# GpSimd's share of the low halves of the split weights is given to VectorE

## Chip, core and metric

One core of a Trainium2 chip. The metric is the time on the device of one execution of the kernel, in microseconds (us); lower is better. TensorE (PE in the profile) does the matmuls, VectorE (DVE), ScalarE (ACT) and GpSimd (POOL) the rest, and SyncE (SP) issues most DMAs.

## What is computed

A layer on 96 nodes with 1024 features, in float32. `xn` is the layer norm of `x`:

```
q, k, v    = xn @ wq.T + bq, ...                 # graph attention, 16 heads of 64
q2, k2, v2 = q @ wiq.T + biq, ...
attn       = softmax(q2 @ k2.T / 8 + mask)       # mask from 3072 typed edges
gnn        = (attn @ v2) @ wo.T + bo
y          = linear_attention(LN(xn)*g1+be1; mq, mk, mv) @ ow + outb     # kf, qf = elu + 1
x1         = xn + y
mix        = x1 + gelu(LN(x1)*g2+be2 @ w1 + b1) @ w2 + b2
x          = x + gnn + mix
out        = x + int8_matmul(quantised LN(x), quantised rhs)
```

Eleven weights of 1024x1024, w1 and w2, and `rhs` (1024x1024) are read once: 45 chunks of 1 MB and 4 of `rhs`.

## The kernel before

**The weights' ring.** SyncE loads the weights in the order q, mk, mq, mv, k, q2, k2, v, ow, v2, w12, wo, four chunks each (w12 one), into a ring of five slots. A slot is loaded again when TensorE has counted `chunk_done` for the chunk in it (L237). TensorE goes through the weights in the same order.

**Two kinds of products.** q, mq, k, q2, k2 and v are made by `project_T` (L851), with the weight as the stationary operand in plain float32. mk, mv, ow, v2 and wo are the *split* weights: a chunk has two *units* of 128x1024, 40 units in all, numbered 0 to 39 (mk 0 to 7, mv 8 to 15, ow 16 to 23, v2 24 to 31, wo 32 to 39). For each, ScalarE writes a rounded *high half* `w_hi` (L363) and counts `w_high`; then another engine writes the *low half* `w_lo` = unit - high half, a 128x1024 subtraction with both inputs in SBUF. TensorE multiplies with three products per half row (L867 high, L868 low, L869 high by the low part of the activations). Both halves lie in six buffers, used in turn; a high half may be written when TensorE is done with the unit six before.

**Who makes the low halves.** The tuple `POOL_UNITS` (1, 3, 5, 7, 8, 10, 12, 14, 16, 17, 18, 22, 24, 27, 30, 33) gives 16 units to GpSimd (L273, semaphore `w_low_pool`), the other 24 to VectorE (L509, 25 instructions, since unit 39 is made in two pieces; semaphore `w_low_dve`). `low_count` works out what TensorE waits for in `unit_ready`.

**VectorE's order by hand.** Around mk: units 0 to 3, eight duplicate counts of the edge list (L587, from PSUM), units 4 to 7, eight more, the mk bias and features, eight more. TensorE's `keys` products feed these counts and in turn wait for the eight before. Around mv: units 8 to 13, the attention mask (L612 to L639, small 96x96 operations), the mq features (L523), units 14 and 15. Then the quantisation of the four column blocks of `rhs` (L649 to L665) between parts of the linear attention; then the softmax in four groups, `shift_scores` (L707 to L713) and `normalise` (L721 to L725); units 18 to 21; copies of the turned probabilities (L736); 22 to 26; x1's sum (L743); 27 to 29; layer norm 2; 30 and 31; its affine step (L497, L500); 32 and 33; the copy of v2's rows (L752); 34; the parts of the attention's output; 35 to 39.

**GpSimd's order.** Small constants; the low half of the activations (L278); the low halves of mk and mv; when the edge product is done (`edge_ps`), the DMAs of the first two blocks of `rhs` (L282, L284); four all-reduces (L288); the low part of y (L296); three bias rows by DMA (L302); low halves of units 16 to 18; xn + out bias (L306); the low part of v (L308); units 22 and 24 ...; and three adds that gather the residual `base_rows` (L311, L314, L318) between the last units.

Of the kernel before, what the change touches and what calls it, by code (L numbers as in the profile page):

```python
# [27 lines left out]
ALU = mybir.AluOpType  # L28
# [32 lines left out]
UNIT0 = {w: KT * i for i, w in enumerate(SPLIT)}  # L61
UNITS = KT * len(SPLIT)
PART_BUFS = 6
PIECE_UNITS = 5

POOL_UNITS = (1, 3, 5, 7, 8, 10, 12, 14, 16, 17, 18, 22, 24, 27, 30, 33)
HEAD_WARM = 12
TAIL_WARM = 24
FIRST = {}
# [13 lines left out]
def build(nc, x, weights, rhs, cols, row_vectors, edge_cols, edge_rows, etw, out):  # L83
    assert CHUNKS % RING == 0
    with ExitStack() as ctx:
        sems = {}

        def ev(name):

            if name not in sems:  # L90
                sems[name] = ctx.enter_context(nc.semaphore(name))
            return sems[name]
# [6 lines left out]
        w_hi = sb("w_hi", [P, PART_BUFS, D], F32R)  # L99
        w_lo = sb("w_lo", [P, PART_BUFS, D], F32R)  # L100
# [91 lines left out]
        def unit(u):  # L192

            return slot(SPLIT[u // KT], (u % KT) // 2)[:, (u % 2) * D:(u % 2 + 1) * D]

        def unit_cols(u):

            return (slice(0, D),) if u < UNITS - 1 else (slice(0, QUARTER), slice(QUARTER, D))

        def low_count(u):  # L200

            return sum((i in POOL_UNITS) == (u in POOL_UNITS) for i in range(u + 1))

        def chunk_count(w, q):

            return FIRST[w] + q + 1
# [42 lines left out]
        @block.gpsimd  # L249
        def _(pool):  # L250
            pool.memset(ident[:, :], 0.0).then_inc(ev("zeros"), 1)
            pool.memset(identb[:, :], 0.0).then_inc(ev("zeros"), 1)
            pool.memset(upper[:, :], 1.0).then_inc(ev("zeros"), 1)
            pool.wait_ge(ev("zeros"), 3)
            pool.affine_select(out=ident[:, :], in_=ident[:, :], compare_op=ALU.not_equal, fill=1.0, base=0,
                               pattern=[[-1, P]], channel_multiplier=1).then_inc(ev("ident"), 1)
            pool.affine_select(out=identb[:, :], in_=identb[:, :], compare_op=ALU.not_equal, fill=1.0, base=0,
                               pattern=[[-1, P]], channel_multiplier=1).then_inc(ev("identb"), 1)

            pool.affine_select(out=upper[:, :], in_=upper[:, :], compare_op=ALU.is_ge, fill=0.0, base=-1,  # L260
                               pattern=[[1, P]], channel_multiplier=-1).then_inc(ev("upper"), 1)
            pool.iota(node_iota[:, :], [[1, N]], base=0, channel_multiplier=0,
                      allow_small_or_imprecise_dtypes=True).then_inc(ev("node_iota"), 1)
            pool.iota(digit_exp[:, :], [[DIGIT, EC]], base=DIGIT0, channel_multiplier=0).then_inc(ev("digit_exp"), 1)
            pool.wait_ge(ev("edge_cols_loaded"), 16)
            pool.tensor_copy(edge_f[:, :, :], edge_i[:, :, :]).then_inc(ev("edge_f"), 1)

            def low_weights(u0, u1):

                for u in range(u0, u1):  # L270
                    if u in POOL_UNITS:
                        pool.wait_ge(ev("w_high"), u + 1)
                        pool.tensor_tensor(w_lo[:, u % PART_BUFS, :], unit(u), w_hi[:, u % PART_BUFS, :], ALU.subtract)\  # L273
                            .then_inc(ev("w_low_pool"), 1)


            pool.wait_ge(ev("ln_high"), 1)
            pool.tensor_tensor(ln_parts[:, :, 1, 0:N], lnT[:, :, :], ln_parts[:, :, 0, 0:N], ALU.subtract)\  # L278
                .then_inc(ev("ln_low"), 1)
            low_weights(0, UNIT0["ow"])  # L280
            pool.wait_ge(ev("edge_ps"), 1)
            pool.dma_start(rhs_stage[:, 0, :], rhs[0]).then_inc(ev("rhs_full0"), 16)  # L282
            pool.wait_ge(ev("kf_rows"), 2)
            pool.dma_start(rhs_stage[:, 1, :], rhs[1]).then_inc(ev("rhs_full1"), 16)  # L284

            for c in range(4):
                pool.wait_ge(ev("rhs_pmax"), c + 1)
                pool.partition_all_reduce(ramax[:, c % 2, :], ramax[:, c % 2, :], P,  # L288
                                          bass.bass_isa.ReduceOp.max).then_inc(ev("rhs_amax"), 1)
                if c == 1:  # L290
                    for i in range(2):
                        pool.wait_ge(ev("rhs_rounded"), i + 1)
                        pool.dma_start(rhs_stage[:, i, :], rhs[2 + i]).then_inc(ev(f"rhs_full{i}"), 16)

            pool.wait_ge(ev("y_high"), 1)
            pool.tensor_tensor(y_parts[:, :, 1, 0:N], yT[:, :, :], y_parts[:, :, 0, 0:N], ALU.subtract)\  # L296
                .then_inc(ev("y_low"), 1)

            u0, u1, u2 = (UNIT0[w] for w in ("ow", "v2", "wo"))
            pool.wait_ge(ev("rhs_rounded"), 4)  # L300
            for i, dst in enumerate((bo_rows, b2_rows, outb_rows)):
                pool.dma_start(dst, row_vectors[2 + i]).then_inc(ev("row_vectors_loaded"), 16)  # L302
            low_weights(u0, u0 + 4)
            pool.wait_ge(ev("row_vectors_loaded"), 48)
            pool.wait_ge(ev("ln_done"), 2)
            pool.tensor_tensor(xn_rows[:, :], xn_rows[:, :], outb_rows, ALU.add).then_inc(ev("xn_outb"), 1)  # L306
            pool.wait_ge(ev("v_high"), 1)
            pool.tensor_tensor(v_parts[:, :, 1, 0:N], vT[:, :, :], v_parts[:, :, 0, 0:N], ALU.subtract)\  # L308
                .then_inc(ev("v_low"), 1)
            low_weights(u0 + 4, u1 + 4)  # L310
            pool.tensor_tensor(base_rows[:, :], x_rows[:, :], bo_rows, ALU.add).then_inc(ev("base"), 1)  # L311
            low_weights(u1 + 4, u1 + 7)
            pool.wait_ge(ev("base"), 1)
            pool.tensor_tensor(base_rows[:, :], base_rows[:, :], b2_rows, ALU.add).then_inc(ev("base"), 1)  # L314
            low_weights(u1 + 7, u2 + 2)
            pool.wait_ge(ev("base"), 2)
            pool.wait_ge(ev("y1_rows"), 2)
            pool.tensor_tensor(base_rows[:, :], base_rows[:, :], y1_rows[:, :], ALU.add).then_inc(ev("base"), 1)  # L318

            for c in range(2):  # L320
                cs = slice(c * QUARTER, (c + 1) * QUARTER)
                pool.wait_ge(ev("ffn"), c + 1)
                pool.tensor_tensor(x1_rows[:, cs], x1_rows[:, cs], xl_rows[:, cs], ALU.add).then_inc(ev("out_ready_pool"), 1)
# [143 lines left out]
        def _(dve):  # L467
            V = nc.vector
# [34 lines left out]
            def low_weights(u0, u1):  # L503

                for u in range(u0, u1):
                    if u not in POOL_UNITS:
                        for i, cs in enumerate(unit_cols(u)):
                            dve.wait_ge(ev("w_high"), u + 1 + i)
                            V.tensor_tensor(w_lo[:, u % PART_BUFS, cs], unit(u)[:, cs], w_hi[:, u % PART_BUFS, cs],  # L509
                                            ALU.subtract).then_inc(ev("w_low_dve"), 1)  # L510

            def rows_plus_bias(w, banks, bias, dst, name):

# [201 lines left out]
            def normalise(g):  # L715
                hs = group_heads(g)
                pg = probs[:, hs[0]:hs[-1] + 1:2, :]
                sm = ssum[:, 4 * g:4 * g + 4]
                rs = rsum[:, 4 * g:4 * g + 4]
                dve.wait_ge(ev("probs_exp"), g + 1)  # L720
                V.tensor_reduce(sm, pg, AX.X, ALU.add).then_inc(ev("ssum"), 1)  # L721
                dve.wait_ge(ev("ssum"), g + 1)
                V.reciprocal(rs, sm).then_inc(ev("rsum"), 1)
                dve.wait_ge(ev("rsum"), g + 1)
                V.tensor_tensor(pg, pg, spread(rs, N), ALU.mult).then_inc(ev("probs"), 1)  # L725

            shift_scores(0)
            for g in range(1, 4):
                shift_scores(g)
                normalise(g - 1)  # L730
            normalise(3)
            low_weights(18, 22)
            for g in (0, 2):
                hs = group_heads(g)
                dve.wait_ge(ev("probs_tr"), g + 1)
# [100 lines left out]
        def _(pe):  # L836
# [32 lines left out]
                return T.matmul(out, parts[:, k, 1, :], w_high, start=False, stop=last, skip_group_check=True)  # L869

            def unit_ready(u):
                pe.wait_ge(ev("w_low_pool" if u in POOL_UNITS else "w_low_dve"), low_count(u))

            def project_rows(w, parts, banks, q):

# [181 lines left out]
            for i in range(len(PIECES)):  # L1057
                for u in range(UNITS - PIECE_UNITS, UNITS):
                    if i == 0:
                        unit_ready(u)  # L1060
                    if i == 1 and u == UNITS - 1:
                        pe.wait_ge(ev("w_low_dve"), low_count(u) + 1)
                    ins = wo_products(i, u)
                ins.then_inc(ev("wo_ps"), 1)

# [71 lines left out]
```

## Time and profile before

| | |
|---|---|
| three runs | 209.45, 218.75, 220.46 us (median 218.75) |
| span of the profiled execution | 209.3 us |
| PE, DVE, ACT, POOL busy | 185.9, 175.7, 91.1, 80.1 us |
| low halves on VectorE / GpSimd | 25 / 16 instructions |
| DMA | 54.45 MB |

The profile is of one execution, by the hardware profiler. Its page has the busy time of each engine, the span in 40 slices, the chain of work that ended last, and the costliest groups of instructions. A group is a line, an engine and an operation with its tiles: how often, busy time in us, mean in ns of one, and the idle time of the engine before them with what ended it. In the views in order of time a row has its start and its length in us, and in brackets the idle time of the engine before it and what ended this. A length takes in the time in which a started instruction is blocked. Matmuls overlap in the records, so that a row's length on PE is more than what it costs.

### The profile page before, as it was taken

The page shows a single profiled execution, that of the slowest core. Times are in us where ns is not written, and L with a number is a line of the kernel's source. Part 1 is how long each engine was busy: PE and PEld are TensorE (multiplying, and loading weights), DVE is VectorE, ACT ScalarE, POOL GpSimd, SP SyncE. Part 2 cuts the span into 40 slices and gives each one's busy share as a digit, 9 for nine tenths or more (in the row PEclk, how much of TensorE's full clock was granted, in tenths as well). Part 3 has the DMA queues.
Part 4 walks back from the last instruction along what each step waited for, and adds up shares of the span by engine and source line. Part 5 has one row for each costly group of instructions (what it writes and reads, how often), then busy time and mean ns, then how long its engine had stood idle before and what let it go on. Part 6 is the DMA issues. An engine that isn't in the chain of part 4 may idle for free.

```text
span 209.3 us, 3463 instructions
## 1 busy us (share of the span) xinstructions
PE 185.9 (89%) x1366; PEld 167.4 (80%) x1366; DVE 175.7 (84%) x240; ACT 91.1 (44%) x136; POOL 80.1 (38%) x49
## 2 busy tenths in 40 slices
PE   7899988999994999999999949996987676699994
PEld 7799956899883999999999949995855454689763
DVE  3789899697896739999949996899899999787874
ACT  2395880227801010166411189526994075174000
POOL 3004894008990030202122006990799949000002
PEclk9999999999999999999999995799999999589999
DMA  5999889978799994884999991988678756000002
GB/s 163 415 424 409 271 338 326 371 271 299 238 349 424 423 418 146 282 304 146 398 424 326 315 349 67 274 335 313 229 274 280 266 194 236 28 3 0 0 0 78
DMA packets 8594, 54.45 MB, mean 260 GB/s; under 512 B 1346, under 2 KB 1730, under 8 KB 2306
## 3 DMA queue, kind: packets, MB, share of 16 engines
q1 hardware_dynamic: 7296, 48.02, 62.6%
q0 software_dynamic: 912, 5.37, 6.9%
q10 hardware_dynamic: 372, 0.85, 1.3%
q8 instruction: 11, 0.18, 0.3%
q14 instruction: 3, 0.02, 0.0%
HBM read 53.85 MB, written 0.39 MB: 259 GB/s over the span
## 4 chain that ended last, share of the span: by engine, by line
DVE 43%; PE 26%; DMA 15%; ACT 7%; issue 6%; SPq 1%; ACTq 0%; DVEq 0%
DVE w_lo L509 13%; DMA ring<-weights 10%; PE bank L851 9%; DMA rhs_stage<-rhs 5%; DVE rhs_stage L662 4%; DVE ramax L649 3%; DVE rinv L660 3%; ACT w_hi L363 3%; DVE kvz L725 3%; PE bank L867 3%; PE bank L868 2%; PE bank L869 2%; PE bank L1068 2%; DVE rhs_stage L665 2%; ACT rhs_stage L369 2%
## 5 line engine op out<-in xcount | busy, mean ns | idle before, releaser
L273 POOL TENSOR_TENSOR w_lo<-ring,w_hi 128x1024 fp32r<-128x1024 f32 x16 | 48.8, 3072 | 19.8 <-ACT w_hi L363 19.7
L509 DVE TENSOR_TENSOR w_lo<-ring,w_hi 128x1024 fp32r<-128x1024 f32 (+2 forms) x25 | 47.9, 1948 | 3.4 <-ACT w_hi L363 3.4
L851 PE MATMUL bank<-xnT,ring 128*128 128x96 f32 x384 | 47.3, 287 | 0.4 <-DMA ring<-weights 0.4
L851 PEld LDWEIGHTS bank<-xnT,ring 128*128 128x128 f32 x384 | 46.5, 203 | 1.2 <-issue 0.6
L363 ACT ACTIVATE w_hi<-ring 128x1024 fp32r<-128x1024 f32 (+2 forms) x41 | 40.5, 1030 | 8.1 <-DMA ring<-weights 4.7
L867 PE MATMUL bank<-w_hi,y_parts 128*128 128x512 f32 x48 | 19.7, 411 | 6.8 <-DVE w_lo L509 6.2
L867 PE MATMUL bank<-w_hi,v_parts 128*128 128x256 f32 (+1 forms) x48 | 16.0, 334 | 3.7 <-DVE w_lo L509 3.4
L868 PE MATMUL bank<-w_lo,y_parts 128*128 128x512 f32 x48 | 18.8, 392 | 0.0
L869 PE MATMUL bank<-w_hi,y_parts 128*128 128x512 f32 x48 | 18.8, 391 | 0.0
L649 DVE TENSOR_REDUCE ramax<-rhs_stage 128x256 f32<-128x2048 f32 x4 | 14.8, 3706 | 4.6 <-DMA rhs_stage<-rhs 4.6
L867 PEld LDWEIGHTS bank<-w_hi,y_parts 128*128 128x128 f32 x48 | 9.0, 188 | 10.9 <-DVE w_lo L509 8.1
L288 POOL PARTITION_ALL_REDUCE ramax<-ramax x4 | 4.9, 1215 | 32.8 <-DVE ramax L649 32.8
L868 PE MATMUL bank<-w_lo,v_parts 128*128 128x256 f32 (+1 forms) x48 | 15.3, 320 | 0.0
L869 PE MATMUL bank<-w_hi,v_parts 128*128 128x256 f32 (+1 forms) x48 | 15.3, 319 | 0.0
L851 PEld LDWEIGHTS bank<-lnT,ring 128*128 128x128 f32 x128 | 14.6, 192 | 0.5 <-issue 0.4
L851 PE MATMUL bank<-lnT,ring 128*128 128x96 f32 x128 | 14.9, 276 | 0.0
L851 PE MATMUL bank<-qT,ring 128*128 128x96 f32 x128 | 14.6, 275 | 0.0
L851 PE MATMUL bank<-kT,ring 128*128 128x96 f32 x128 | 14.5, 275 | 0.0
L851 PEld LDWEIGHTS bank<-qT,ring 128*128 128x128 f32 x128 | 14.5, 192 | 0.0
L851 PEld LDWEIGHTS bank<-kT,ring 128*128 128x128 f32 x128 | 14.4, 192 | 0.0
L867 PEld LDWEIGHTS bank<-w_hi,v_parts 128*128 128x128 f32 x48 | 9.2, 191 | 5.9 <-DVE w_lo L509 4.6
L369 ACT ACTIVATE rhs_stage<-rhs_stage 128x2048 f32<-128x2048 f32 x4 | 7.6, 1911 | 13.6 <-DVE rhs_stage L665 13.6
(188 smaller groups left out, 300.9 us busy)
## 6 DMA issues: line engine op xcount, KB each, us to landing
ring<-weights SPq DMA_DIRECT2D x45, 1024.0 KB, 6.9
rhs_stage<-rhs POOLq DMA_DIRECT2D x4, 1024.0 KB, 9.5
rhs_stage<-row_vectors POOLq DMA_DIRECT2D x3, 384.0 KB, 4.6
x_rows<-x_in SPq DMA_DIRECT2D x1, 384.0 KB, 3.4
rhs_stage<-row_vectors ACTq DMA_DIRECT2D x1, 384.0 KB, 8.7
rscale<-row_vectors ACTq DMA_DIRECT2D x1, 384.0 KB, 5.8
out_rows<-xn_rows SPq DMA_DIRECT2D x4, 96.0 KB, 1.7
cols_sb<-cols SPq DMA_DIRECT2D x1, 44.5 KB, 3.9
```

What stands on the lines that cost most here:

```text
L273: pool.tensor_tensor(w_lo[:, u % PART_BUFS, :], unit(u), w_hi[:, u % PART_BUFS, :], ALU.subtract)\
L363: A.activation(w_hi[:, u % PART_BUFS, cs], unit(u)[:, cs], ACT.Copy).then_inc(ev("w_high"), 1)
L369: A.activation(st, st, ACT.Copy, bias=ROUND).then_inc(ev("rhs_magic"), 1)
L509: V.tensor_tensor(w_lo[:, u % PART_BUFS, cs], unit(u)[:, cs], w_hi[:, u % PART_BUFS, cs], ALU.subtract).then_inc(ev("w_low_dve"), 1)
L649: V.tensor_reduce(ramax[:, c % 2, :], rhs_stage[:, c % 2, :].rearrange("p (k n) -> p n k", k=KT), AX.X, ALU.max, apply_absolute_value=True ...
L660: V.reciprocal(rinv[:, c % 2, :], sc).then_inc(ev("rhs_inv"), 1)
L662: V.tensor_tensor(st, st, rinv[:, c % 2, :].unsqueeze(1).to_broadcast([P, KT, 256]), ALU.mult)\
L725: V.tensor_tensor(pg, pg, spread(rs, N), ALU.mult).then_inc(ev("probs"), 1)
L851: ins = T.matmul(tiles(banks[j // TPB])[:, j % TPB, :], slot(w, q)[:, ((j % 2) * KT + k) * P:((j % 2) * KT + k + 1) * P], src[:, k, :], st ...
L867: T.matmul(out, parts[:, k, 0, :], w_high, start=first, stop=False, skip_group_check=True)
L868: T.matmul(out, parts[:, k, 0, :], w_low, start=False, stop=False, skip_group_check=True)
L869: return T.matmul(out, parts[:, k, 1, :], w_high, start=False, stop=last, skip_group_check=True)
```

## The change

VectorE makes all 40 low halves. `POOL_UNITS`, `low_count` and GpSimd's `low_weights` with its five calls are gone; the two semaphores are one, `w_low`, and `unit_ready` waits for u + 1. VectorE's calls stand where they were and now take every unit of their range; units 16, 17 and 18, which were GpSimd's or at the head of `low_weights(18, 22)`, are made between the softmax groups.

```diff
-POOL_UNITS = (1, 3, 5, 7, 8, 10, 12, 14, 16, 17, 18, 22, 24, 27, 30, 33)
...
@@ GpSimd
-            def low_weights(u0, u1):
-
-                for u in range(u0, u1):
-                    if u in POOL_UNITS:
-                        pool.wait_ge(ev("w_high"), u + 1)
-                        pool.tensor_tensor(w_lo[:, u % PART_BUFS, :], unit(u), w_hi[:, u % PART_BUFS, :], ALU.subtract)\
-                            .then_inc(ev("w_low_pool"), 1)
...
-            low_weights(0, UNIT0["ow"])
             pool.wait_ge(ev("edge_ps"), 1)
             pool.dma_start(rhs_stage[:, 0, :], rhs[0]).then_inc(ev("rhs_full0"), 16)
...
-            low_weights(u0, u0 + 4)
...
-            low_weights(u0 + 4, u1 + 4)
             pool.tensor_tensor(base_rows[:, :], x_rows[:, :], bo_rows, ALU.add).then_inc(ev("base"), 1)
-            low_weights(u1 + 4, u1 + 7)
             pool.wait_ge(ev("base"), 1)
             pool.tensor_tensor(base_rows[:, :], base_rows[:, :], b2_rows, ALU.add).then_inc(ev("base"), 1)
-            low_weights(u1 + 7, u2 + 2)
...
@@ VectorE
                 for u in range(u0, u1):
-                    if u not in POOL_UNITS:
-                        for i, cs in enumerate(unit_cols(u)):
-                            dve.wait_ge(ev("w_high"), u + 1 + i)
-                            V.tensor_tensor(w_lo[:, u % PART_BUFS, cs], unit(u)[:, cs], w_hi[:, u % PART_BUFS, cs],
-                                            ALU.subtract).then_inc(ev("w_low_dve"), 1)
+                    for i, cs in enumerate(unit_cols(u)):
+                        dve.wait_ge(ev("w_high"), u + 1 + i)
+                        V.tensor_tensor(w_lo[:, u % PART_BUFS, cs], unit(u)[:, cs], w_hi[:, u % PART_BUFS, cs],
+                                        ALU.subtract).then_inc(ev("w_low"), 1)
...
             for g in range(1, 4):
                 shift_scores(g)
                 normalise(g - 1)
+                low_weights(15 + g, 16 + g)
             normalise(3)
-            low_weights(18, 22)
+            low_weights(19, 22)
...
@@ TensorE
             def unit_ready(u):
-                pe.wait_ge(ev("w_low_pool" if u in POOL_UNITS else "w_low_dve"), low_count(u))
+                pe.wait_ge(ev("w_low"), u + 1)
```

## Rows read from the trace of the kernel before

**Rows 1.** Busy time by engine, and GB/s of the DMAs in 40 slices (page).

```profile
PE 185.9 (89%) x1366; PEld 167.4 (80%) x1366; DVE 175.7 (84%) x240; ACT 91.1 (44%) x136; POOL 80.1 (38%) x49
...
GB/s 163 415 424 409 271 338 326 371 271 299 238 349 424 423 418 146 282 304 146 398 424 326 315 349 67 274 335 313 229 274 280 266 194 236 28 3 0 0 0 78
```

**Rows 2.** Waits grouped: who waited for whom, us in total, times, longest.

```profile
PE bank L867 <- DVE w_lo L509: 9.6, 7, 2.8
```

**Rows 3.** The page's groups of instructions: the low halves on both engines.

```profile
L273 POOL TENSOR_TENSOR w_lo<-ring,w_hi 128x1024 fp32r<-128x1024 f32 x16 | 48.8, 3072 | 19.8 <-ACT w_hi L363 19.7
L509 DVE TENSOR_TENSOR w_lo<-ring,w_hi 128x1024 fp32r<-128x1024 f32 (+2 forms) x25 | 47.9, 1948 | 3.4 <-ACT w_hi L363 3.4
```

**Rows 4.** GpSimd's low halves by source line: ns min/median/max.

```profile
L273 POOL TENSOR_TENSOR w_lo<-ring,w_hi x16: 2348/3330/4545, 21.6 to 172.7; 128x1024 fp32r<-128x1024 f32 x16
```

**Rows 5.** Both engines in order of time, 145 to 155 us.

```profile
145.43 2.35 DVE L509 TENSOR_TENSOR w_lo<-ring,w_hi 128x1024 fp32r<-128x1024 f32 x2
...
149.76 3.29 POOL L273 TENSOR_TENSOR w_lo<-ring,w_hi 128x1024 fp32r<-128x1024 f32 x1
...
151.63 2.49 DVE L509 TENSOR_TENSOR w_lo<-ring,w_hi 128x1024 fp32r<-128x1024 f32 x1
```

**Rows 6.** In order of time, mk: VectorE, then TensorE.

```profile
21.34 1.21 DVE L509 TENSOR_TENSOR w_lo<-ring,w_hi 128x1024 fp32r<-128x1024 f32 x1
...
28.88 6.00 DVE L509 TENSOR_TENSOR w_lo<-ring,w_hi 128x1024 fp32r<-128x1024 f32 x2
...
31.61 0.50 PE L867 MATMUL bank<-w_hi,y_parts 128*128 128x512 f32 x1 [1.25 <-DVE w_lo L509]
...
34.93 0.50 PE L867 MATMUL bank<-w_hi,y_parts 128*128 128x512 f32 x1 [0.33 <-DVE w_lo L509]
```

**Rows 7.** In order of time, mv: VectorE, then TensorE.

```profile
48.98 1.21 DVE L509 TENSOR_TENSOR w_lo<-ring,w_hi 128x1024 fp32r<-128x1024 f32 x1
...
56.93 2.24 DVE L614 TENSOR_SCALAR kT<-ident 96x96 f32<-96x96 f32 x1
...
64.71 0.55 DVE L523 TENSOR_SCALAR negT<-mqT 128x768 f32<-128x768 f32 x1
...
50.26 3.78 PE L851 MATMUL bank<-lnT,ring 128*128 128x96 f32 x32
...
66.44 0.50 PE L867 MATMUL bank<-w_hi,y_parts 128*128 128x512 f32 x1 [2.80 <-DVE w_lo L509]
```

**Rows 8.** In order of time: GpSimd's first rhs load, VectorE, TensorE.

```profile
61.41 0.74 POOL L282 DMA_DIRECT2D rhs_stage<-rhs  x1
...
78.75 0.17 DVE L671 COPY z_sb<-bank 128x8 f32<-128x8 f32 x1 [3.56 <-PE bank L956]
...
124.44 2.31 PE L987 MATMUL bank<-negT,mqT 64*96 64x96 f32 x32 [2.77 <-ACT negT L342]
```

**Rows 9.** VectorE's groups from 131.29 to 170.27 us.

```profile
L509 DVE TENSOR_TENSOR w_lo<-ring,w_hi 128x1024 fp32r<-128x1024 f32 x9 | 20.3, 2288 | 1.0 <-ACT w_hi L363 1.0
L725 DVE TENSOR_TENSOR kvz<-kvz,rsum 96x384 f32<-96x384 f32 x4 | 7.0, 1759 | 0.1
...
L713 DVE TENSOR_TENSOR kvz<-kvz,smax 96x384 f32<-96x384 f32 x2 | 2.1, 1048 | 0.1
```

**Rows 10.** DMA issues: count, KB each, median us to landing (page).

```profile
ring<-weights SPq DMA_DIRECT2D x45, 1024.0 KB, 6.9
rhs_stage<-rhs POOLq DMA_DIRECT2D x4, 1024.0 KB, 9.5
```

**Rows 11.** In order of time, v2's end: VectorE, then TensorE.

```profile
175.44 3.37 DVE L509 TENSOR_TENSOR w_lo<-ring,w_hi 128x1024 fp32r<-128x1024 f32 x1
...
179.51 2.83 PE L1033 MATMUL bank<-late 96*64 96x96 f32 x32 [1.91 <-issue]
```

**Rows 12.** Stretches: busy us of PE, PEld, DVE, ACT, POOL; granted clock; DMA.

```profile
125.00:130.00 5.00, 5.00 (x44) 4.83 (x41) 3.83 (x7) 4.87 (x4) 2.56 (x3) 0.63 0.28 107
...
180.00:185.00 5.00, 5.00 (x39) 4.04 (x35) 3.02 (x6) 2.59 (x7) 0.00 (x0) 0.57 0.00 0
```

More of the change, by code:

```diff
@@ L198, in unit_cols @@
             return (slice(0, D),) if u < UNITS - 1 else (slice(0, QUARTER), slice(QUARTER, D))
-        def low_count(u):
-            return sum((i in POOL_UNITS) == (u in POOL_UNITS) for i in range(u + 1))
         def chunk_count(w, q):
@@ L297, in _ @@
                 .then_inc(ev("y_low"), 1)
-            u0, u1, u2 = (UNIT0[w] for w in ("ow", "v2", "wo"))
             pool.wait_ge(ev("rhs_rounded"), 4)
@@ L1061, in _ @@
                     if i == 1 and u == UNITS - 1:
-                        pe.wait_ge(ev("w_low_dve"), low_count(u) + 1)
+                        pe.wait_ge(ev("w_low"), u + 2)
                     ins = wo_products(i, u)
```

## Prediction

> **What bounds the kernel now.** I read the busy line of the page first: PE is busy for 89% of the span, VectorE for 84%, GpSimd for 38% [rows 1]. VectorE is nearly as full as TensorE, and the change gives it more work, so the first question is what its time is made of. The waits, grouped, say that VectorE already holds TensorE up: 9.6 us in 7 waits go to low halves that VectorE makes [rows 2]. The groups of the page then show something odd. A low half is the same instruction on both engines, 128x1024 with two inputs in SBUF; GpSimd's 16 take 3.07 us each in the mean, VectorE's 25 take 1.95 [rows 3], yet GpSimd's fastest takes 2.35 [rows 4] and two of VectorE's in a row, with GpSimd idle, take 2.35 together, 1.15 to 1.2 each [rows 5]. The view in order of time explains it. GpSimd's instruction at 149.76 ends at 153.05; VectorE's, which starts at 151.63, ends only at 154.12, about 1.1 us after GpSimd is done [rows 5]. So where both read SBUF with two inputs they take turns, and each waits for the whole of the other's instruction. One turn of both costs about 3.4 us for two units, or 1.7 a unit; VectorE alone makes one in 1.15. The other victims are VectorE's own short operations: L614, a 96x96 operation, takes 2.24 us while GpSimd makes low halves [rows 7], and one of the four L725 multiplications takes so long that their mean is 1.76 us [rows 9].
>
> **The change, part by part.**
>
> *Removed and added work.* GpSimd loses 16 instructions; VectorE gains 16 x 1.15 = 18.4 us, and loses the waits for GpSimd's low halves. ScalarE's high halves, the weights' DMAs and the matmuls stay as they are. The semaphore merge costs nothing: one wait instead of one. I go through the stretches in which TensorE needs units.
>
> *mk (units 0 to 7).* VectorE's first low half starts at 21.34 [rows 6]. TensorE waits 1.25 us at 31.61 for unit 4 and 0.33 at 34.93 for unit 6. VectorE makes these two in 6.00 us from 28.88, blocked both times [rows 6]. After, it makes units 0 to 3 one behind another from 21.34, 4.6 us in all, so its eight duplicate counts still start near 26 and end near 29. Units 4 to 7 follow at 1.15 us each: 30.2, 31.4, 32.5, 33.7. Their high halves are made by ScalarE while the duplicates are counted. TensorE takes about 1.4 us a unit (below), so each is in time. Saved: 1.25 + 0.33 = 1.6 us.
>
> *mv (units 8 to 15).* TensorE starts at 50.26 + 3.6 = 53.8, and at 63.64 = 66.44 - 2.80 it has done seven units (1.4 each) and waits 2.80 us for unit 15. VectorE makes it last, behind the mask of the attention: L614, 2.24 us, and its neighbour of the same form are blocked. L523, of 128x768, takes 0.55 [rows 7]; for an eighth of that I estimate 0.25. So about 4 us of the stretch from 56.93 to 64.71 is blocking [rows 7]. After, all counted 1.6 us earlier: first low half at 47.4, six units with about 1 us of waiting for high halves to 55.3, mask in 7.8 - 4 = 3.8 us to 59.1, 0.5 for the mq features, units 14 and 15 done at 60.8 and 61.9. TensorE wants unit 14 at 53.8 - 1.6 + 8.4 = 60.6 and unit 15 at 62.0. Saved: 2.8 us, bounded by 1.8 (my steps 1 us late) and 2.8, since the wait is gone then.
>
> *What is moved.* GpSimd now reaches the issue of the first two rhs loads without its eight low halves before them: not at 61.41 [rows 8] but once the edge product is done, near 50.2 - 1.6 = 48.6 [rows 7]. They share the queues with mv's last chunks and k's first. A weight chunk lands 6.9 us after issue in the median, an rhs load 9.5 [rows 10]. VectorE's long rhs chain does not gain from the earlier load: before its second part it waits 3.56 us for a product of TensorE at 78.75 [rows 8], so it moves with TensorE. So does the wait of 2.77 us at 124.44 before the scores, which hangs on that chain [rows 8]: it stays. Nothing gained or lost from 68 to 125 beyond the shift.
>
> *Scores, ow, v2 (units 16 to 31).* GpSimd makes 16, 17 and 18 while VectorE does the softmax, and VectorE is blocked nearly throughout. From 131.29, its first softmax sum, to 170.19, its first low half behind the second layer norm, VectorE has 38.9 us. Its nine low halves there (the ninth is the one at the end) take 20.3 us where 9 x 1.21 = 10.9 would do. L725 and L713 work on 96x384: from 1024 elements in 1.21 I estimate 0.55 for one, so L725's 7.0 should be 2.2 and L713's 2.1 should be 1.1. And 1.0 is a wait for a high half [rows 9]. Unblocked work is thus 38.9 - 9.4 - 4.8 - 1.0 - 1.0 = 22.7 us. The change adds six units (16, 17, 18, 22, 24, 27): 22.7 + 6 x 1.15 = 29.6, ending at 160.9 by the clock of before. But GpSimd keeps five instructions of the same kind here: one residual add, the low half of v and three base adds. At 2.35 us for four and 1.8 for the smaller they can block VectorE for 11.2 us. Now that GpSimd has nothing else to do, two of the base adds run early, at units 21 to 24, right where VectorE makes low halves without a pause. Bounds: 0 and 11.2. I take 9.4, close to the upper end, since VectorE has few instructions here that read PSUM or one input and are not blocked. End: 170.3, where it is now 170.19. Gain 0, between -1.9 and +9 (TensorE's own fourteen units at 1.4 and its transposes, from 140.5, end near 161).
>
> *w1 to probabilities times v.* TensorE waits for the affine step before w1, and then 1.91 us at 179.51; the second wait ends when VectorE has copied v2's rows, behind unit 32, whose low half takes 3.37 us from 175.44 because of GpSimd's last base add [rows 11]. After, GpSimd is silent: units 30, 31, the affine step without its blocked last part, then units 32 and 33 in 2.3 us and the copy 0.7. The affine step ends 0.5 earlier, the copy about 1.5. Saved 1.5 in all, bounded by 0.5 and 2.5.
>
> *The clock.* From 180 to 185 the granted clock is 0.57 of full, so about 4.3 us run at the lower of the two levels, 1.2 GHz, behind those two waits [rows 12]. At most half of that, 2.1 us, comes back if the shorter waits keep it up. I count nothing.
>
> **A rule beside the rows.** The rows show a blocked VectorE instruction that ends a full own length after GpSimd's [rows 5]. The Trainium skill, page "SBUF — State Buffer", section "Who interferes with whom", has the port as a lock held for the whole instruction, given to whoever issues first; by it each of GpSimd's five remaining instructions could hold VectorE in full, which would make the sum about 2 us worse than mine. That is the rival B below, priced from rows.
>
> **Sum.** The profiled execution has a span of 209.3 us, which goes with the lowest run, 209.45; the median of the three shown is 218.75, since two runs are at 218.75 and 220.46. 209.45 - 1.6 - 2.8 - 0 - 1.5 = 203.5 us (-2.8%).
>
> **Rivals.** A, *more than forecast*: GpSimd's five instructions meet VectorE's PSUM reads and pauses. For it: one base add now lies beside the statistics of the layer norm and blocks nothing. Against it: it runs earlier afterwards. With half of the blocking gone (5 us) and the clock kept up (2): 196.5.
> B, *no change to speak of*: VectorE is the bound from 131 to 172, all 11.2 us are paid, and mv saves only 1.8: 203.5 + 1.9 + 1.0 = 206.4 (-1.5%).
> C, *slower*: the two rhs loads meet mv's chunks. Two loads of a megabyte at the 424 GB/s of the fullest slices [rows 1] are 5 us of all queues. If they come ahead of the chunk of units 14 and 15, its high halves are late; it decides once that chunk lands later than some 10 us after issue, against 6.9 now. Then 5 us go back and more, and a TensorE idle for that long may draw lower clock as after the wait of 2.77 us: 0.63 of full from 125 to 130, 1.9 us lost there [rows 12], and about as much again behind it. 203.5 + 5 + 3.7 = 212.2. Against it: nine low halves and the mask lie between landing and need.
> D, *the upper group*: whatever puts two of the three runs 9.3 us higher does so with the median of the changed kernel: 203.5 + 9.3 = 212.8, still 2.7% under the 218.75 that it compares with. The profile of one execution can't say what it is.
>
> **How the numbers follow.** Forecast 0.40, A 0.17, B 0.18, C 0.07, D 0.18. The predicted time is the likeliest, 203.5; its own range is 201 to 205.2. Leaving out half of A and a part of C and D gives 197 to 213. Faster by over 2% (about what a measurement of this kernel can tell from no change): the forecast, A, and D, less the edge of the forecast near -2%: 0.70. Within 2%: B and that edge, 0.21. Slower: C and a little unknown, 0.09.
>
> **What would show it.** Low halves (then one group of 41): mean near 1.4 us, not 1.95, those with GpSimd idle at 1.2. L614 back to some 0.25. No wait of TensorE for low halves before 70 us, and unit 15's first product at 62.0, not 66.44. The rhs loads issued near 49. The wait before the scores still 2.8 us, ending near 120. VectorE's first low half behind the second layer norm, now at 170.19, at about 165.9 (forecast), under 162 (A) or over 167.5 (B). The prediction is wrong if VectorE's low halves are no faster without GpSimd, or if TensorE waits for high halves in mv.

## The result, and the profile after

The changed kernel takes 201.92 us in the median of its runs (199.04 to 205.77), the kernel before 218.48 (209.45 to 220.46). The ratio is 0.950, with a 95% interval of 0.936 to 0.965. It leaves out runs of either kernel that lie over 1.5% above its fastest, which is why it is not the ratio of the medians.

The profiled execution of the changed kernel has a span of 204.0 us, against 209.3. Its page:

```profile
PE 186.2 (91%) x1366; PEld 169.0 (83%) x1366; DVE 169.5 (83%) x256; ACT 90.6 (44%) x136; POOL 35.9 (18%) x33
...
L488 DVE TENSOR_TENSOR w_lo<-ring,w_hi 128x1024 fp32r<-128x1024 f32 (+2 forms) x41 | 53.8, 1364 | 0.0
```

These answer to [rows 1, 3]. VectorE has 16 instructions more, and is busy for 169.5 us where it was busy for 175.7. Its 25 low halves took 47.9 us; all 41 now take 53.8. Sixteen more instructions cost 5.9 us of its time, and its other operations became shorter by more than that.

The waits, grouped, answer to [rows 2]:

```profile
PE bank L847 <- DVE w_lo L488: 5.4, 5, 1.8
```

In order of time, the rows of the changed kernel that answer to [rows 6, 7, 8]:

```profile
26.02 4.62 DVE L488 TENSOR_TENSOR w_lo<-ring,w_hi 128x1024 fp32r<-128x1024 f32 x4
...
51.72 6.89 DVE L488 TENSOR_TENSOR w_lo<-ring,w_hi 128x1024 fp32r<-128x1024 f32 x6
...
58.70 0.20 DVE L593 TENSOR_SCALAR kT<-ident 96x96 f32<-96x96 f32 x1
...
53.48 0.74 POOL L267 DMA_DIRECT2D rhs_stage<-rhs  x1 [29.80 <-PE bank L913]
...
68.44 7.36 PE L831 MATMUL bank<-xnT,ring 128*128 128x96 f32 x64 [0.72 <-DMA ring<-weights]
...
124.77 2.94 PE L967 MATMUL bank<-negT,mqT 64*96 64x96 f32 x32 [2.52 <-ACT negT L322]
```

The reader is to see three things. Low halves come at 4.62 / 4 = 1.15 us each, whole groups of them without a gap. The 96x96 operation of the mask (L614 before, L593 now) is back from 2.24 to 0.20 us. And TensorE has no wait for a low half between mk and the scores; its one wait there, but for the one right before the scores, is 0.72 us for k's first chunk.

**Where the time went.** One table of anchors says more than the total. Each column is the time between two rows of the trace: TensorE's first split product (mk), its first product of the scores, the transposes of the second layer norm, the probabilities' product (pv), VectorE's first sum of x1, and the end.

| us | to mk | mk to scores | scores to transposes | transposes to pv | pv to x1 | x1 to end |
|---|---|---|---|---|---|---|
| before | 24.07 | 100.37 | 45.89 | 9.18 | 11.93 | 17.86 |
| changed | 28.74 | 96.03 | 44.43 | 7.30 | 9.65 | 17.85 |
| difference | +4.67 | -4.34 | -1.46 | -1.88 | -2.28 | -0.01 |

The sum is -5.3, the difference of the spans. The first column has nothing to do with the change: over the thirteen traced executions of this document it goes from 24.07 to 28.74 us, whichever engine makes the low halves. In this execution TensorE waited 1.64 us for q's first chunk, and the clock then fell to 1.2 GHz:

```profile
9.88 7.00 PE L831 MATMUL bank<-xnT,ring 128*128 128x96 f32 x32 [1.64 <-DMA ring<-weights]
...
10.00:15.00 5.00, 5.00 (x24) 5.00 (x25) 2.22 (x9) 4.95 (x5) 0.00 (x0) 0.50 1.02 429
```

(The second row is one of stretches: busy us of PE, PEld, DVE, ACT and POOL, then the granted clock, the DMA share and GB/s.) Without this column the change is worth 10.0 us in this pair of executions.

The last columns before the end, in order of time and in stretches; they answer to [rows 11, 12]:

```profile
173.59 2.02 PE L1005 MATMUL bank<-lnT,ring 128*128 128x96 f32 x16 [0.22 <-DVE lnT L480]
...
176.50 1.54 PE L1013 MATMUL bank<-late 96*64 96x96 f32 x32 [0.89 <-issue]
...
175.00:180.00 5.00, 4.11 (x48) 3.46 (x47) 4.21 (x7) 3.00 (x8) 0.00 (x0) 1.00 0.49 197
180.00:185.00 5.00, 5.00 (x44) 5.00 (x43) 5.00 (x6) 4.61 (x6) 0.00 (x0) 1.00 0.01 3
```

The waits are 0.22 and 0.89 us, and the granted clock stays at full behind them, where it was 0.57 before. The same 32 products of pv take 1.54 us instead of 2.83.

### The profile page after: what moved, and what is told of

The parts are those of the page before. It is cut to its first block, busy times and chain, and to the rows that moved or that the text cites. A ratio compares the mean times of both kernels' runs of the same rounds, so it can differ in the third digit from the quotient of the medians.

```text
span 204.0 us, 3463 instructions
## 1 busy us (share of the span) xinstructions
PE 186.2 (91%) x1366; PEld 169.0 (83%) x1366; DVE 169.5 (83%) x256; ACT 90.6 (44%) x136; POOL 35.9 (18%) x33
## 4 chain that ended last, share of the span: by engine, by line
PE 41%; DVE 36%; DMA 14%; ACT 4%; issue 3%; SPq 1%; ACTq 0%
PE bank L831 19%; DVE w_lo L488 12%; DMA ring<-weights 9%; DMA rhs_stage<-rhs 5%; DVE rhs_stage L641 5%; PE bank L847 4%; PE bank L849 4%; PE bank L848 4%; DVE ramax L628 4%; DVE rinv L639 3%; PE bank L1048 3%; DVE rhs_stage L644 2%; ACT rhs_stage L349 2%; PE bank L1061 1%; DVE kvz L704 1%
## 5 line engine op out<-in xcount | busy, mean ns | idle before, releaser
L488 DVE TENSOR_TENSOR w_lo<-ring,w_hi 128x1024 fp32r<-128x1024 f32 (+2 forms) x41 | 53.8, 1364 | 0.0
L831 PE MATMUL bank<-xnT,ring 128*128 128x96 f32 x384 | 49.9, 296 | 2.4 <-DMA ring<-weights 2.4
L831 PEld LDWEIGHTS bank<-xnT,ring 128*128 128x128 f32 x384 | 49.0, 212 | 3.5 <-issue 3.5
L322 ACT ACTIVATE kT<-bank,cols_sb 128x96 f32<-128x96 f32 x8 | 2.1, 340 | 21.9 <-PE bank L831 21.9
```

The lines of the kernel that those rows point to most:

```text
L831: ins = T.matmul(tiles(banks[j // TPB])[:, j % TPB, :], slot(w, q)[:, ((j % 2) * KT + k) * P:((j % 2) * KT + k + 1) * P], src[:, k, :], st ...
```

## The experiments

The theory: two instructions, one of VectorE and one of GpSimd, that both read two inputs in SBUF exclude each other for their whole length. The first rival: GpSimd's units were simply late, and TensorE waited for them. The trace before speaks against it already, with 1.0 us of such waits beside the 9.6 us for VectorE's units [rows 2]:

```profile
PE bank L867 <- POOL w_lo L273: 1.0, 2, 0.6
```

A second question came up with the table: how much of the gain is the clock.

### GpSimd reads as before, but for nothing

```diff
             pool.wait_ge(ev("w_high"), u + 1)
-            pool.tensor_tensor(w_lo[:, u % PART_BUFS, :], unit(u), w_hi[:, u % PART_BUFS, :], ALU.subtract)
+            pool.tensor_tensor(spare, cols, cols, ALU.subtract)     # 128x1024, cols repeated by its access pattern
```

(against the kernel before, on top of the change, and shortened; `spare` is memory that is free at that time, and GpSimd waits for each of these instructions before it goes on)

> The changed kernel, but GpSimd does, at the places and behind the waits of its old low halves, 16 subtractions of 128x1024 with both inputs in SBUF whose result nobody uses. VectorE still makes all 40 low halves and TensorE waits for nothing of GpSimd's. Theory (each engine's instruction with two SBUF inputs blocks the other's for its whole length): VectorE's low halves go from a mean near 1.36 us back to about 2 us or more, L614's counterpart back to over 2 us, and the time to 209 us or more, since VectorE now has all the work and all the blocking. Rival (the gain is that TensorE no longer waits for GpSimd's late low halves, or that the order is better): the time stays within 2 us of the changed kernel's 199 to 201 of its lower runs.

226.39 us in the median (222.71 to 227.29), beside 214.36 for the kernel before on that chip (seven runs, 212.57 to 219.38 but for one of 364.17). It is the slowest of all. The low halves and half of the instructions added (the other eight write elsewhere, with a mean of 2514 ns), from its page:

```profile
L509 DVE TENSOR_TENSOR w_lo<-ring,w_hi 128x1024 fp32r<-128x1024 f32 (+2 forms) x41 | 69.2, 1737 | 0.2 <-ACT w_hi L364 0.2
L274 POOL TENSOR_TENSOR rhs_q<-cols_sb 128x1024 f32<-128x1024 f32 x8 | 22.5, 2815 | 21.0 <-ACT w_hi L364 20.4
```

Nothing uses what the added instructions write, and no wait of TensorE's is for GpSimd; still the changed kernel loses 24 us. So the work's mere presence on GpSimd costs it, and the first rival falls. One part of the expectation missed: the mean of a low half is 1.74 us, not 2, and the mask's small operation stays at 0.19 us, since GpSimd's reads and VectorE's mask no longer fell together.

### GpSimd writes, and reads nothing

```diff
-            pool.tensor_tensor(spare, cols, cols, ALU.subtract)
+            pool.iota(spare, [[1, D]], base=0, channel_multiplier=0)     # twice at each place
```

> The same, but each of the 16 places has two iotas of 128x1024 on GpSimd, which write SBUF and read nothing, about as long together as one subtraction. Theory (it is the reads that collide): VectorE's low halves stay near 1.36 us in the mean and the time within 2 us of the changed kernel, 199 to 203. Rival (any work of GpSimd in SBUF holds VectorE up): low halves near 2 us and a time as in the run with subtractions, 209 or more. The VectorE instructions that could be held up even so are the ones with one input and one output in SBUF, such as the two small ones of the mask.

202.6 us (200.39 to 205.05), ratio to the kernel before 0.945 (0.935 to 0.954), where the changed kernel has 0.950. The same two groups:

```profile
L509 DVE TENSOR_TENSOR w_lo<-ring,w_hi 128x1024 fp32r<-128x1024 f32 (+2 forms) x41 | 53.7, 1364 | 0.0
L274 POOL IOTA rhs_q<- 128x1024 f32 x16 | 15.8, 987 | 22.3 <-ACT w_hi L364 21.5
```

The low halves have the mean of the changed kernel to the nanosecond, 1364, with 32 instructions of 0.99 us on GpSimd among them. For instructions with two inputs it is the reads that exclude each other. Writes are not free for every instruction, though. In the mask, operations of 0.27 us with one tensor in SBUF in and one out took 0.87 and 0.73 us beside two iotas:

```profile
58.17 2.04 POOL L274 IOTA rhs_q<- 128x1024 f32 x2 [2.76 <-ACT w_hi L364]
...
58.35 0.87 DVE L635 TENSOR_SCALAR kT<-kT,wmask 96x96 f32<-96x96 f32 x1
```

(With the iotas ahead of them GpSimd's residual adds came later: the stretch from the scores to the transposes is 42.20 us, the one to pv 9.46, with a wait of 3.04 us, and the one from pv to x1 11.28, at a lower clock. The total is the same by that exchange.)

This is what the Trainium skill says on the page "SBUF — State Buffer", section "Who interferes with whom", of a VectorE instruction with two SBUF inputs: it contends with a GpSimd instruction that reads SBUF, not with one that only writes it. These two runs agree.

### The change in two parts

```diff
 # GpSimd keeps its units of mk and mv
-POOL_UNITS = (1, 3, 5, 7, 8, 10, 12, 14, 16, 17, 18, 22, 24, 27, 30, 33)
+POOL_UNITS = (1, 3, 5, 7, 8, 10, 12, 14)
 # or those of ow, v2 and wo
+POOL_UNITS = (16, 17, 18, 22, 24, 27, 30, 33)
```

(the first with VectorE's order of the changed kernel, the second with that of the kernel before)

> One part of the change undone: GpSimd keeps its eight units of mk and mv (1, 3, 5, 7, 8, 10, 12, 14); VectorE makes all of 16 to 39, in the changed order. By the working of the prediction this gives back the 4.4 us of waits in mk and mv: TensorE waits some 1.6 us in mk and 2.8 us for unit 15 again, and the time is the changed kernel's plus 4.4, about 204 to 205 where that has 199.5 to 200.8. Rival (mk and mv gave nothing, since the changed trace starts its scores no earlier than before, 124.8 against 124.4): no more than 1 us slower than the changed kernel.

209.46 us (205.89 to 212.09). The two waits are back, the first longer than before (1.97 us, where it was 1.25):

```profile
33.91 0.66 PE L868 MATMUL bank<-w_hi,y_parts 128*128 128x512 f32 x1 [1.97 <-DVE w_lo L509]
...
69.74 0.50 PE L868 MATMUL bank<-w_hi,y_parts 128*128 128x512 f32 x1 [2.83 <-DVE w_lo L509]
```

From mk to the scores it takes 103.16 us, 7.1 more than the changed kernel, and not the 4.4 expected. The granted clock was down from 30 to 40 us and from 80 to 90 in this execution (0.91, 0.75, 0.69 and 0.63 in the four stretches of 5 us), which is where I put what the longer wait leaves; no run shows it apart. From the transposes on it is the changed kernel: 7.30 and 9.66 us.

> The other part undone: VectorE makes all of mk and mv; GpSimd keeps 16, 17, 18, 22, 24, 27, 30 and 33 at their old places. Theory: the 4.4 us of mk and mv stay gained and nothing else, so about 205 (209.45 - 4.4); the waits before w1 and before the probabilities' product come back at 1.5 and 1.9 us, and behind them a stretch at the lower clock. Rival (all the gain comes from mk and mv, the rest is a wash as predicted): about 201.

209.09 us (203.45 to 213.44), the widest spread among the changed kernels, and 4 us more than the 205 expected. From mk to the scores 95.27 us, so the early gain is whole. From the transposes to pv 9.19 and from pv to x1 11.54, as in the kernel before but for 0.4 us: both waits and the lower clock are back. What was not expected lies between, from the scores to the transposes: 48.98 us, 3.1 more than before. TensorE reaches ow early and finds unit 19 not made, since GpSimd put three low halves in a row ahead of one short multiplication of VectorE's:

```profile
127.33 6.96 POOL L273 TENSOR_TENSOR w_lo<-ring,w_hi 128x1024 fp32r<-128x1024 f32 x3
...
128.43 6.29 DVE L725 TENSOR_TENSOR kvz<-kvz,rsum 96x384 f32<-96x384 f32 x1
...
144.29 0.80 PE L867 MATMUL bank<-w_hi,y_parts 128*128 128x512 f32 x1 [5.80 <-DVE w_lo L509]
```

The medians are 4.9 and 5.3 us under the 214.36 us that the kernel before has on that chip, with a ratio of 0.969 (0.957 to 0.980) for the first run; the second scatters too much for one. So neither half is the whole of the change, and what the early half is worth alone stays open to some us.

### The clock, alone

The kernel before, with products whose result nobody uses in the two waits ahead of w1 and pv (the waits that these products need for their own operands are left out here):

```diff
+            for _ in range(6):
+                T.matmul(bank[7][:, :], rhs_q[:, 0, 0:P], rhs_q[:, 0, 0:HALF], start=True, stop=True)
             pe.wait_ge(ev("ln2T"), 2)
...
+            for _ in range(7):
+                T.matmul(bank[7][:, :], rhs_q[:, 0, 0:P], rhs_q[:, 0, 0:HALF], start=True, stop=True)
             pe.wait_ge(ev("v2_rows_a"), 1)
```

> The kernel before, with 6 and 7 bf16 products of 512 columns in TensorE's waits of 1.6 us ahead of w1 and of 1.9 us ahead of the probabilities' product, and nothing else. Theory (a part of the gain that the forecast left out is the clock that no longer falls at 176 to 184 us): that stretch goes and the kernel before gets 1.5 to 2.3 us faster. Rival (the clock there is not drawn by these two waits): no change.

214.09 us (210.28 to 216.66) beside 217.02; the ratio of 0.993 has an interval of 0.975 to 1.011, so the total decides nothing. The anchors do:

```profile
185.37 1.54 PE L1039 MATMUL bank<-late 96*64 96x96 f32 x32 [0.41 <-issue]
...
195.02 0.42 DVE L773 TENSOR_TENSOR xn_rows<-bank,x_rows 96x256 f32<-96x256 f32 x1
```

195.02 - 185.37 = 9.65 us from pv to x1, exactly the changed kernel's figure, against 11.93 in the kernel before; nothing in that stretch was touched. So the 2.28 us of this column are the clock, and filling TensorE's idle time ahead brings them back. It is one execution, but the others bear it out: four with longer waits ahead (the kernel before, the reads, the iotas and the late units) ran at a lower clock behind them and take 11.28 to 12.26 us; nine with the clock up take 9.65 or 9.66. The total did not follow clearly; in this execution the clock was down behind other waits for low halves (0.50 from 150 to 155 us, 0.70 from 170 to 175).

### The runs' spread

The changed kernel once more, on the chip of the run above and the two below:

> The changed kernel once more, beside the three that follow on one chip. Expected 199 to 206 us over its runs. If what separates its runs is the time that TensorE spends at the lower clock, then span x mean granted clock is nearly the same for all of them (195.5 to 197.5, as in its four runs so far, which had spans of 197.3 to 204.0 at 0.991 to 0.967), and for the kernel before it is 201.5 to 204. Rival: the product varies as much as the span.

202.25 us (200.67 to 205.44), the kernel before 217.02 (212.64 to 224.25), ratio 0.946 (0.937 to 0.955). Span times mean granted clock is 193.7 to 196.5 here, and 200.0 to 204.2 for the kernel before, whose spans go from 209.7 to 222.1 at clocks of 0.968 to 0.915. So the spread of the kernel before, 12 us, goes mostly with time at the lower clock, as 4 us are left of it in the product; the changed kernel has less such time, 0.964 to 0.991 over both sets. For the changed kernel the product still varies by 3 us where the span varies by 5, and goes lower than expected, so it is a rough measure there.

### The wait before the scores

```diff
             pe.wait_ge(ev("yT"), 2)
+            pe.wait_ge(ev("rhs_rounded"), 1)
+            for _ in range(11):
+                T.matmul(bank[4][:, :], rhs_q[:, 0, 0:P], rhs_q[:, 0, 0:HALF], start=True, stop=True)
             pe.wait_ge(ev("k2T"), 2)
```

> The changed kernel with 11 bf16 products of 512 columns, whose result is overwritten, in TensorE's 2.5 us wait for k2 before the scores. Theory (the stretch at the lower clock that follows, 0.58 and 0.73 of full from 125 to 135 us of the profiled execution, is drawn by the idle time and costs 2.1 + 1.3 = 3.4 us): no such stretch, and 3 us less than the changed kernel at the same point, since the 11 products take about 2.4 us and fit into the wait. Rival (the clock falls there whatever TensorE does, or the v products and the softmax are not on the path): no gain, or a loss of up to 1 us.

201.34 us (200.65 to 202.34), ratio to before 0.945, where the changed kernel has 0.946. The clock did stay up:

```profile
125.00:130.00 5.00, 5.00 (x47) 5.00 (x46) 3.42 (x7) 4.34 (x9) 1.72 (x3) 1.00 0.67 190
```

and the time did not fall by 3 us. From the scores to the transposes it takes 43.49 us against 44.43: TensorE does the v products faster and then waits longer for VectorE, 1.64 us for the first unit that it finds missing. So this stretch at the lower clock costs at most about 1 us, as VectorE sets the end there. What went, in four runs, is the spread: 1.7 us, where the changed kernel has 4.8.

### GpSimd's five that were left

```diff
 # GpSimd
-            pool.tensor_tensor(base_rows[:, :], x_rows[:, :], bo_rows, ALU.add).then_inc(ev("base"), 1)
-            pool.wait_ge(ev("base"), 1)
-            pool.tensor_tensor(base_rows[:, :], base_rows[:, :], b2_rows, ALU.add).then_inc(ev("base"), 1)
             pool.wait_ge(ev("base"), 2)
-            pool.wait_ge(ev("y1_rows"), 2)
+            pool.wait_ge(ev("bn"), 5)
 # VectorE
             low_weights(22, 27)
+            V.tensor_tensor(base_rows[:, :], x_rows[:, :], bo_rows, ALU.add).then_inc(ev("base"), 1)
+            dve.wait_ge(ev("base"), 1)
+            V.tensor_tensor(base_rows[:, :], base_rows[:, :], b2_rows, ALU.add).then_inc(ev("base"), 1)
```

> The changed kernel with the five instructions that GpSimd kept in the ow and v2 stretch cut to three: the first two residual adds are made by VectorE behind unit 26, and the third waits for the statistics of the second layer norm. Theory (each of GpSimd's blocks VectorE's low halves for some 2.3 us, an add on VectorE itself costs 1.15): VectorE reaches the layer norm 2 x 1.2 + 2.3 = 4 to 5 us earlier, and the time falls by 2 to 4 us, as TensorE's waits in v2 (1.75 and 1.67 us in the profile of the changed kernel) are what can go. Rival (VectorE is not the bound there any more): within 1 us of the changed kernel.

198.98 us (196.06 to 201.7), ratio to before 0.921 (0.913 to 0.928), against the changed kernel's 0.946 (0.937 to 0.955). (VectorE's wait for the loaded bias rows is left out of the edit above.) The two adds and units 22 to 26 in the changed kernel, in order of time, and then in this one:

```profile
149.49 3.39 POOL L293 TENSOR_TENSOR x_rows<-x_rows,rhs_stage 96x1024 f32<-96x1024 f32 x1
152.96 3.24 POOL L295 TENSOR_TENSOR x_rows<-x_rows,rhs_stage 96x1024 f32<-96x1024 f32 x1
...
148.77 10.79 DVE L488 TENSOR_TENSOR w_lo<-ring,w_hi 128x1024 fp32r<-128x1024 f32 x5
```

```profile
148.05 5.75 DVE L485 TENSOR_TENSOR w_lo<-ring,w_hi 128x1024 fp32r<-128x1024 f32 x5
153.72 1.22 DVE L716 TENSOR_TENSOR x_rows<-x_rows,rhs_stage 96x1024 f32<-96x1024 f32 x1
```

Five low halves take 10.79 us with two adds on GpSimd beside them, and 5.75 without. Done by VectorE, the two adds cost 2.4. All low halves have a mean of 1189 ns now. The 5.0 us of difference are two adds of GpSimd's and the end of v's low part before them, which bears out the 2.35 us for each in the prediction.

The total is clearly lower, but the one traced execution does not show where. It is the longest of the four (201.7 us), and takes 44.86 us from the scores to the transposes, where the changed kernel's two take 44.43 and 45.53. In it two of the three instructions that GpSimd keeps fell on the softmax, where two multiplications of 0.55 us took 2.38 and 2.20; TensorE waited 3.43 and 2.18 us for units 18 and 19, with the clock down to 0.53 behind. What the adds give once such waits are smaller is seen in the last run below, 41.72 us in place of 43.49 with the 11 products alone.

### The early rhs loads, and the start

```diff
 # one kernel
+            pool.wait_ge(ev("w_high"), 16)
             pool.dma_start(rhs_stage[:, 0, :], rhs[0]).then_inc(ev("rhs_full0"), 16)
 # the other
+            warm_up(5)
             pe.wait_ge(ev("xnT_a"), 1)
```

> The changed kernel, with GpSimd's first two rhs loads held until the last high half of mv is made (about 57 us), near where they were issued before. It tells what the early loads cost, which the prediction took as nothing: in the changed trace TensorE waits 0.72 us for k's first chunk and VectorE 4.5 us for mv's bias rows, which took 9.8 us to land against 5.8 before. Theory of the prediction (hidden): the same time within 1 us. Rival (the early loads push mv's and k's chunks back): 1 us faster, both waits gone.

202.67 us (198.37 to 204.75): no difference in the total that could be told. In the trace both waits for a DMA are gone, and mv's bias rows land in 5.6 us instead of 9.8, so the early loads do delay others. From mk to the scores it takes 95.32 us, where the changed kernel's two executions have 96.03 and 95.91. That difference is not the price of the early loads: two other executions with loads as early, the run with the adds on VectorE and the one with the late units on GpSimd, have 95.33 and 95.27. They had no wait before the scores, after a stretch at a lower clock from 75 us on (0.66 and 0.76 in the first 5 us). The loads' cost is hidden, or too small to be seen here.

> The changed kernel with 5 more of the start's warm-up products behind the first transposes. In the changed kernel's two profiled executions the clock was down from about 8 to 17 us and the first q chunks took 7.0 instead of 3.8 us; in others it was not. Theory (short idle times before the first chunk draw it, and it explains a good part of the spread of 199 to 206 between its runs): the early stretch is gone in the profile, the runs lie closer together, at 199 to 202, median 1 to 3 us lower than the 202.3 of the changed kernel. Rival (the early clock loss is hidden behind the loads of the first weights, which arrive at their own pace): the median stays within 1 us.

202.41 us (199.51 to 203.51) against 202.25, measured at another time: the median stays. In its profile the early stretch at the lower clock is missing and mk starts at 24.79 us (28.74 and 27.45 in the changed kernel's two), but in that execution the wait before the scores was 3.19 us and the clock 0.50 behind it. One execution with a full clock at the start does not show that the products hold it up: the kernel before and the run with the 11 products had it too, without them. This stays open.

### All together

The adds on VectorE, the 11 products and the 5:

> What the runs so far favour, together: the changed kernel with the residual adds as in the run with the adds on VectorE (196.1 to 201.7), the 11 products in the wait before the scores, and the 5 at the start. The products before the scores brought nothing by themselves since VectorE's softmax and low halves are what ow waits for, but took the spread away (200.7 to 202.3). Expected: 195 to 198, median 196.5. Rival (the clock stretches cost nothing in this version either): median near 199 as without the products.

198.29 us (197.72 to 198.75) beside 220.16 for the kernel before, ratio 0.930 (0.917 to 0.942). The expected 195 to 198 was missed; the rival's 199 is as near. From the scores to the transposes 41.72 us, the least of all. Its median is 0.7 us under that of the run with the adds alone, which ran at another time on the same chip and whose two lowest runs, 196.06 and 196.51, are lower than all of these. So no gain by the products is shown. What goes with them is a smaller spread: 1.0 us over four runs, against 5.6.

## Why the prediction was right, and where it was not

It gave 203.5 us, 197 to 213, faster with 0.70. Measured: 201.92, faster. By its steps:

- **The exclusion and its price** (1.15 us alone, 2.35 for one of GpSimd's): shown, by the run with reads against the one with writes, and by 10.79 against 5.75 us for the same five units. That the two take turns is not the whole rule: a multiplication of 0.55 us took 6.29 while GpSimd made three low halves in a row.
- **mk and mv, 1.6 + 2.8 = 4.4 us**: the column has 4.34, and 4.46 in the second execution of the changed kernel. Right, by the mechanism named, as both waits are gone. The early loads did meet k's first chunk (rival C's mechanism), but a wait of 0.72 us took the place of rival C's 5, and it does not show in the stretch to the scores.
- **The wait before the scores stays**: 2.52 and 2.79 us in the two executions. Right for them; where TensorE comes later to that point, it is gone.
- **Scores, ow, v2: gain 0**: 1.46 and 0.36 in the two executions of the changed kernel. The working held: by what VectorE's instructions take over their unblocked lengths, the five instructions of GpSimd cost it 8.2 us in the first and 9.4 in the second, where 9.4 was taken. Where exactly they fall moves it by 1 us.
- **w1 to pv: 1.5**: 1.88, within the bounds.
- **The clock: counted as nothing, at most 2.1**: this is the step that failed. It came back in whole, 2.28 us, in the changed kernel's executions, above its bound by a little. The prediction had the row and the cause, but judged that shorter waits would not be enough; two waits of 0.22 and 0.89 us in place of 1.57 and 1.91 were.
- **Rival D, the upper group, 0.18**: did not happen. The spread of the kernel before goes mostly with time at the lower clock, as its spans and clocks beside the repeated run show. A change that takes waits away may also take away the occasions for it, so that the two would not be independent, as rival D had them; that is argued, not shown.
- **5% measured, 2.8% in the sum**: the sum starts at the lowest run of the kernel before, 209.45. Beside it stand the changed kernel's lowest, 199.04 and 200.78, and not the median of 201.92; so the sum of 5.9 us was some 3 to 4 short. The columns say of what: 2.28 of the clock, 1.46 or 0.36 of the scores' stretch, 0.4 of the one behind it. That the median came so close to 203.5 is in part luck.
- **The lock rule's rival B**: its extra 1.9 us did not show. In the changed trace v's low part on GpSimd fell in part on VectorE's two copies from PSUM, which took 1.10 us together, no longer than without it, as the prediction argued.

## What to carry to other kernels

Before work is shared between VectorE and GpSimd, look at how long one instruction takes alone and beside the other engine. If both read SBUF with two inputs, GpSimd's help costs VectorE the length of GpSimd's instruction, here 2.35 us for a unit that VectorE makes in 1.15, and every other two-input operation of VectorE pays as well, as do some with one input (the mask's 2.24 us for 0.20). When a wait of TensorE is priced, look at the granted clock behind it: the low stretch may cost as much as the wait, as from pv to x1, or next to nothing, as behind the scores, where VectorE sets the end.

## What was not expected of the hardware

That GpSimd's writes cost VectorE's low halves nothing at all, 1364 ns in the mean with and without 32 iotas, and yet tripled a short one-input operation of the mask. That GpSimd may get three instructions ahead of one of VectorE's. That a stretch at a granted clock of 0.58, from 125 to 130 us, can be nearly free: with it and without, the median of the kernel is the same within 1 us. And that the time from pv to x1 repeats to 0.01 us over nine executions of eight kernels (9.65 or 9.66) whenever the clock is up, so that for this stretch a comparison of anchors settles what totals, which scatter by 5 us, cannot. The stretch from the scores to the transposes is not so steady: 1.1 us lie between two executions of one kernel.
